# Third attention's first head pair in four score banks, first feed-forward's ranks for the second half from column sums, and two K pieces moved behind it

### What is the reference?

```python
# first feed-forward: each of 8 experts takes its cap = 64 likeliest of 256 rows
scores = jnp.einsum('BTC,CE->BTE', x, gate_w)
probs = jax.nn.softmax(scores, axis=-1)
top_p, top_idx = jax.lax.top_k(jnp.transpose(probs, (0, 2, 1)), cap)
xin = jnp.take_along_axis(x[:, None, :, :], top_idx[..., None], axis=2)
h = jax.nn.gelu(jnp.einsum('BElC,ECH->BElH', xin, w1), approximate=False)
y = jnp.einsum('BElH,EHC->BElC', h, w2) * top_p[..., None]
out = jnp.zeros((B, T, C), x.dtype).at[b_idx, top_idx].add(y)
# third attention: 16 heads of 64
xn = _layernorm(x, ln_gamma, ln_beta)
q = (xn @ w_q).reshape(B, SQ, NUM_HEADS, DIM_HEAD)
k, v = jnp.split(context @ w_kv, 2, axis=-1)          # each reshaped to 16 heads
sim = jnp.einsum('bqhd,bkhd->bhqk', q * SCALE, k)
out = jnp.einsum('bhqk,bkhd->bqhd', jax.nn.softmax(sim, axis=-1), v)
return (out.reshape(B, SQ, INNER) @ w_out + b_out) * jnp.tanh(gate[0])
```

### What was edited?

The count for the second half of the rows goes over that half's 128 columns only. What half 1 loses to half 0 is taken from the flags of half 0: eight matmuls of these flags with a column of ones give, for every row of half 1, how many rows of half 0 were not ahead of it, and one VectorE instruction turns 128 minus that into ranks. Two of eight K pieces (6 and 7) are projected behind the feed-forward, in the norm and at the opening of the second attention, where filler matmuls stood, in other banks, and their 16-bit copies on GpSimd come after the second attention's. In the third attention the second half of the first pair's scores has two banks of its own, `sides`, and the eviction of the third query bank comes ahead of the first row copy.

```diff
@@ -574,11 +574,14 @@
 
-    def tensor(self, pe, project_values=None, beside=None):
+    def tensor(self, pe, project_values=None, beside=None, first=None):
         c, s, lead = self.core, self.s, self.lead
...
             pe.wait_ge(*signal)
-        keep_warm(c, pe, c.ps[0], 3)
+        if first is None:
+            keep_warm(c, pe, c.ps[0], 3)
+        else:
+            first(pe)
         self.leading(pe, 0)
@@ -1048,14 +1051,14 @@
         self.gate = Gate(core, 0, norm, core.ps[0])
-        super().__init__(core, "ffn0", {"later": 1 + QC, "rows": len(ROW_BANKS), "ranked": QC, "hot": QC, "hotw": QC, "xg_mm": 1, "xg_cp": 1,
+        super().__init__(core, "ffn0", {"later": 1 + QC, "rows": len(ROW_BANKS), "ranked": 3, "lost": 1, "one16": 1, "hot": QC, "hotw": QC, "xg_mm": 1, "xg_cp": 1,
                                         "back_tr": QC, "back_cp": QC, "up": PAIRS, "gelu": PAIRS, "hT": PAIRS, "hT_cp": PAIRS, "down": PAIRS,
...
         self.later = core.pbuf[:, 6144:6144 + QC * S].rearrange("p (q t) -> p q t", q=QC)
-        self.rank = self.gate.rank
+        self.rank, self.one16 = self.gate.rank, self.sb("one16", [P, 1], BF16)
         self.beaten = core.pbuf[:, 2560:2560 + QC * EXPERTS * S // 2].bitcast(BF16).rearrange("p (q e t) -> p q e t", q=QC, e=EXPERTS)
@@ -1086,7 +1089,13 @@
             ins.then_inc(s["rows"].sem, 1)
-        kv.tensor(pe, (2, 3, 4, 5))
+        kv.tensor(pe, (2,))
+        pe.wait_ge(*s["one16"].at(1))
+        pe.wait_ge(*s["ranked"].at(1))
+        for e in range(EXPERTS):
+            ins = pe.matmul(c.ps[4][:, e:e + 1], self.beaten[:, 0, e, P:S], self.one16[:, :], start=True, stop=True)
+        ins.then_inc(s["lost"].sem, 1)
+        kv.tensor(pe, (3,))
 
@@ -1094,9 +1103,9 @@
             if q == 0:
-                kv.tensor(pe, (6,))
+                kv.tensor(pe, (4,))
         ins.then_inc(s["xg_mm"].sem, 1)
-        kv.tensor(pe, (7,))
+        kv.tensor(pe, (5,))
         pe.wait_ge(*s["xg_cp"].at(1))
@@ -1147,10 +1156,10 @@
         fetch_table(c, act, ACT.Gelu)
-        kv.scalar(act, (6,))
+        kv.scalar(act, (4,))
         act.wait_ge(*s["xg_mm"].at(1))
         act.activation(self.xg, c.ps[1][:, :], ACT.Copy).then_inc(s["xg_cp"].sem, 1)
-        kv.scalar(act, (7,))
+        kv.scalar(act, (5,))
         for p in range(PAIRS):
@@ -1164,6 +1173,7 @@
         s = self.s
+        pool.memset(self.one16[:, :], 1.0).then_inc(s["one16"].sem, 1)
         pool.memset(self.later[:, :, :], 1.0).then_inc(s["later"].sem, 1)
@@ -1182,22 +1192,31 @@
             bank, e = ROW_BANKS[n][0], ROW_BANKS[n][1][k]
-            return dve.scalar_tensor_tensor(out=self.beaten[:, q, e, :], in0=self.later[:, q, :], scalar=self.gate.we[:, q, e:e + 1],
-                                            in1=c.ps[bank][:, k * S:k * S + S], op0=ALU.mult, op1=ALU.is_lt, accum_out=self.rank[:, q, e:e + 1])
-        for n in range(2):
-            dve.wait_ge(*s["rows"].at(n + 1))
-            for k in range(len(ROW_BANKS[n][1])):
-                for q in range(QC):
-                    count(n, k, q)
+            at = slice(q * P, S)
+            return dve.scalar_tensor_tensor(out=self.beaten[:, q, e, at], in0=self.later[:, q, at], scalar=self.gate.we[:, q, e:e + 1],
+                                            in1=c.ps[bank][:, k * S + q * P:k * S + S], op0=ALU.mult, op1=ALU.is_lt,
+                                            accum_out=self.rank[:, q, e:e + 1])
+
+        def one_hot(q):
+            dve.tensor_tensor(self.hot[q], over(c.iota[:, 0:CAP], EXPERTS), bc_last(self.rank[:, q, :], CAP), ALU.is_equal
+                              ).then_inc(s["hot"].sem, 1)
+        dve.wait_ge(*s["rows"].at(1))
         for q in range(QC):
-            for n in range(2, len(ROW_BANKS)):
+            count(0, 0, q)
+        for q in range(QC):
+            for n in range(1, len(ROW_BANKS)):
                 dve.wait_ge(*s["rows"].at(n + 1))
...
             dve.wait_ge(*s["ranked"].at(q + 1))
-            dve.tensor_tensor(self.hot[q], over(c.iota[:, 0:CAP], EXPERTS), bc_last(self.rank[:, q, :], CAP), ALU.is_equal
-                              ).then_inc(s["hot"].sem, 1)
+            if q == 0:
+                one_hot(0)
+        dve.wait_ge(*s["lost"].at(1))
+        dve.scalar_tensor_tensor(out=self.rank[:, 1, :], in0=self.rank[:, 1, :], scalar=float(P), in1=c.ps[4][:, 0:EXPERTS],
+                                 op0=ALU.add, op1=ALU.subtract).then_inc(s["ranked"].sem, 1)
+        dve.wait_ge(*s["ranked"].at(3))
+        one_hot(1)
 
@@ -1221,14 +1240,14 @@
         self.banks = banks
-        self.k_banks = [core.ps[i] for i in (1, 2, 3, 2, 3, 2, 3, 5)]
+        self.k_banks = [core.ps[i] for i in (1, 2, 3, 2, 3, 5, 7, 4)]
 
...
         for p in pieces:
-            if 3 <= p <= 6:
+            if p in (3, 4):
                 pe.wait_ge(*s["ev"].at(p - 1))
@@ -1239,7 +1258,8 @@
         for i in units:
-            pe.wait_ge(*s["ev"].at(HP + i - int(i > 1)))
+            if i > 0:
+                pe.wait_ge(*s["ev"].at(HP + i - int(i > 1)))
             k, half = divmod(i, 2)
@@ -1257,10 +1277,10 @@
 
-    def gpsimd(self, pool):
-
-        c, s = self.core, self.s
-        for p in range(HP):
+    def gpsimd(self, pool, pieces):
+
+        c, s = self.core, self.s
+        for p in pieces:
             pool.wait_ge(*s["ev"].at(p + 1))
@@ -1357,23 +1377,31 @@
 
+    def score_banks(self, i):
+
+        return self.sides if i == 1 else self.scored
+
     def scores(self, pe, p, hf):
...
         i = 2 * p + hf
+        banks = self.score_banks(i)
+        if i == 1:
+            pe.wait_ge(*s["q_full"].at(4))
         if hf == 0:
...
             r = slice(DW * k, DW * k + DW)
-            wait(pe, s["exped"], 2 * i + k - 1)
-            pe.matmul(self.scored[k][:, :], self.minus[r, :], over(self.rows[r, p % 2, :], 2), start=True, stop=False, skip_group_check=True)
+            if i >= 2:
+                pe.wait_ge(*s["exped"].at(k + 1 if i == 2 else 2 * i + k - 1))
+            pe.matmul(banks[k][:, :], self.minus[r, :], over(self.rows[r, p % 2, :], 2), start=True, stop=False, skip_group_check=True)
         for kk in range(2):
...
                 r = slice(DW * k, DW * k + DW)
-                ins = pe.matmul(self.scored[k][:, kk * S:kk * S + S], c.ks2[r, p, kc * P:kc * P + P], self.qs2[r, p, :], start=False, stop=True,
+                ins = pe.matmul(banks[k][:, kk * S:kk * S + S], c.ks2[r, p, kc * P:kc * P + P], self.qs2[r, p, :], start=False, stop=True,
                                 skip_group_check=True)
@@ -1381,7 +1409,7 @@
         if half == 0:
-            pe.wait_ge(*s["exped"].at(4 * p + 2))
+            pe.wait_ge(*s["exped"].at(4 * p + (2 if p else 4)))
             wait(pe, s["un"], p - 1)
@@ -1485,18 +1513,17 @@
                 act.wait_ge(*s["s2"].at(4 * p + 2 * hf + k + 1))
-                act.activation(self.pT[p % 2][:, k, 2 * hf:2 * hf + 2, :], self.scored[k][:, :].rearrange("p (k q) -> p k q", k=2),
+                act.activation(self.pT[p % 2][:, k, 2 * hf:2 * hf + 2, :], self.score_banks(2 * p + hf)[k][:, :].rearrange("p (k q) -> p k q", k=2),
                                ACT.Exp).then_inc(s["exped"].sem, 1)
...
             self.leading_queries(act, b)
-            if b < 2:
-                self.queries(act, b)
+            self.queries(act, b)
         act.wait_ge(*s["zeroed"].at(3))
...
             exponentials(p, 0)
-            if p < 2:
-                self.queries(act, p + 2)
+            if p == 1:
+                self.queries(act, 3)
             exponentials(p, 1)
@@ -1843,7 +1870,7 @@
         kv3 = NarrowKV(c, 3, B45, at1.s2_done)
-        at1.bank_waits, at1.late_waits = [], [kv3.s["k_ev"].at(1), kv3.s["v_cp"].at(1)]
+        at1.bank_waits, at1.late_waits = [], [kv3.s["k_ev"].at(1), kv3.s["v_cp"].at(1), kv2.s["ev"].at(HP)]
         n3 = Norm(c, "norm3", B45, again=float(np.finfo(np.float32).eps), gain=c.cols[:, COLS["lnw"]:COLS["lnw"] + 1])
@@ -1974,10 +2001,11 @@
                 by_head(pool.tensor_copy, c.wk[3], c.attn_w[3][:, 1, :]).then_inc(c.w_turned.sem, 1)
-                kv2.gpsimd(pool)
+                kv2.gpsimd(pool, range(6))
                 n2.gpsimd(pool)
...
                 at1.gpsimd(pool)
+                kv2.gpsimd(pool, (6, 7))
                 n3.gpsimd(pool)
@@ -2007,6 +2035,10 @@
                 n7.gpsimd(pool)
+
+            def opening(pe):
+                pe.wait_ge(*kv3.s["k_ev"].at(1))
+                kv2.tensor(pe, (7,))
 
@@ -2032,10 +2064,11 @@
                 kv3.tensor_v(pe)
-                n2.tensor(pe, (c.ps[7], 3))
-                keep_warm(c, pe, c.ps[7], 3)
+                kv2.tensor(pe, (6,))
+                n2.tensor(pe)
+                keep_warm(c, pe, c.ps[6], 3)
                 at1.project(pe)
-                at1.tensor(pe, beside=lambda eng, i: kv2.tensor_v(eng, (i,)))
+                at1.tensor(pe, beside=lambda eng, i: kv2.tensor_v(eng, (i,)), first=opening)
```

(6 more changed lines are left out.)

### Where does the old version spend its time?

The page is one execution under the profiler, slowest core; times in us unless marked ns, Lnnn a source line. Parts: engine busy times, 40 slices in busy tenths (PEclk is TensorE's granted clock), DMA queues, the critical chain, the costliest instruction groups (busy, mean ns, idle before and its releaser), DMA issues.

```text
span 330.4 us, 6294 instructions; the slowest of 8 cores (329.1 to 330.6 us)
## 1 busy us (share of the span) xinstructions
PE 312.5 (95%) x2330; PEld 188.7 (57%) x2330; DVE 208.5 (63%) x586; ACT 168.6 (51%) x348; POOL 83.3 (25%) x148
## 2 busy tenths in 40 slices
PE   8899999999999999999998899999899999899986
PEld 2244446547334448989955455656689934344464
DVE  3989944944687735544447598786422159996543
ACT  2467764451588854333464544342444435676352
POOL 5500141290210102000020775750480031000000
PEclk9999999999999999999999999999999999999999
DMA  7689994038980163000077000000700000000000
GB/s 171 135 153 338 354 289 148 1 77 175 245 254 2 35 115 77 0 3 0 0 269 242 2 0 2 0 2 0 231 4 2 1 0 2 0 2 3 0 0 16
DMA packets 10689, 27.67 MB, mean 84 GB/s; under 512 B 1627, under 2 KB 5284, under 8 KB 10276
## 3 DMA queue, kind: packets, MB, share of 16 engines
q1 hardware_dynamic: 10228, 26.44, 28.8%
q10 hardware_dynamic: 432, 0.85, 1.1%
HBM read 25.79 MB, written 1.44 MB: 82 GB/s over the span
## 4 chain that ended last, share of the span: by engine, by line
PE 73%; DVE 9%; issue 8%; ACT 4%; POOL 2%; POOLq 0%; DVEq 0%; ACTq 0%
PE ps L961 12%; PE ps L976 9%; PE ps L509 5%; PE ps L528 5%; PE ps L1376 4%; PE ps L1393 3%; PE ps L495 3%; PE ps L481 3%; PE ps L114 2%; PE ps L1233 2%; DVE junk L722 2%; PE ps L1244 2%; PE ps L456 2%; PE ps L446 2%; PE ps L1371 1%
## 5 line engine op out<-in xcount | busy, mean ns | idle before, releaser
L722 DVE CUSTOM_DVE_ANT_0 junk<-ps,masks 128x512 bf16<-128x512 f32 x64 | 41.2, 687 | 6.3 <-PE ps L481 5.7
L961 PE MATMUL ps<-xn,weights_a 128*128 128x256 f32 x186 | 43.0, 380 | 0.0
L677 ACT ACTIVATE pbuf<-ps 128x512 f32<-128x512 f32 x64 | 35.9, 596 | 7.2 <-PE ps L509 6.8
L961 PEld LDWEIGHTS ps<-xn,weights_a 128*128 128x128 f32 x186 | 34.1, 190 | 4.0
L509 PE MATMUL ps<-qs,ks 98*128 98x256 bf16 (+1 forms) x192 | 30.3, 273 | 0.6 <-ACT qs L660 0.2
L1488 ACT ACTIVATE pbuf<-ps 128x512 f32<-128x512 f32 x32 | 17.4, 595 | 24.6 <-PE ps L1376 24.6
L528 PE MATMUL ps<-pbuf,vs 128*9 128x256 f32 x384 | 27.9, 381 | 0.6 <-ACT pbuf L677 0.3
L1534 DVE TENSOR_REDUCE mx<-ps 128x1 f32<-128x512 f32 x32 | 20.6, 685 | 12.0 <-PE ps L1344 11.9
L995 ACT ACTIVATE pbuf<-ps,cols 128x256 f32<-128x256 f32 x32 | 15.1, 474 | 24.7 <-PE ps L961 22.9
L677 ACT ACTIVATE pbuf<-sc 128x512 f32<-128x512 f32 x32 | 20.0, 630 | 11.0 <-DVE sc L732 11.0
L1035 DVE SCALAR_TENSOR_TENSOR xs<-ps,gate_we,xs 128x128 f32<-128x128 f32 x32 | 9.9, 347 | 24.2 <-PE ps L976 23.9
(11 more groups left out here) (257 smaller groups left out, 575.8 us busy)
## 6 DMA issues: line engine op xcount, KB each, us to landing
weights_a<-in_ffn_w SPq DMA_DIRECT2D x8, 512.0 KB, 11.0
weights_a<-in_ffn_w SPq DMA_DIRECT2D x2, 2048.0 KB, 13.6
ks<-k_slots SPq DMA_DIRECT2D x6, 384.0 KB, 8.0
wide<-in_wide_w SPq DMA_DIRECT2D x1, 2048.0 KB, 20.0
weights_b<-in_ffn_w SPq DMA_DIRECT2D x4, 512.0 KB, 24.3
weights_a<-in_ffn_w1a SPq DMA_DIRECT2D x4, 512.0 KB, 10.0
weights_a<-in_ffn_w1b SPq DMA_DIRECT2D x4, 512.0 KB, 11.1
k_slots<-kparts SPq DMA_DIRECT2D x9, 128.0 KB, 3.4
```

Of the source, the lines that this page charges most:

```text
L677: act.activation(c.pT[g % 2][:, n % GROUP, 2 * hf:2 * hf + 2, :], scores, ACT.Exp).then_inc(s["exped"].sem, 1)
L722: dve.tensor_tensor_reduce(c.junk[:, k, :], c.ps[2 * (u % 2) + k][:, :], other[q], 1.0, -3.4e38, ALU.add, ALU.max, c.mx[:, q, n:n + 1]).th ...
L961: ins = pe.matmul(c.ps[i % 4][:, g * S:g * S + S], w[:, e, f * P:f * P + P], c.xnT[:, :], start=True, stop=True)
```

### How long did it take before?

| | before |
|---|---|
| median of 3 runs | 332.77 us |
| the profiled execution, its own time | 333.29 us |
| its span on the slowest core | 330.4 us |
| spans of the 8 cores | 329.1 to 330.6 us |
| TensorE busy | 312.5 us, 95% |
| VectorE busy | 208.5 us, 63% |
| ScalarE busy | 168.6 us, 51% |
| GpSimd busy | 83.3 us, 25% |
| chain that ended last: TensorE, VectorE, issue, ScalarE | 73%, 9%, 8%, 4% |

### Faster or slower?

The edit hardly moved the run time (-0.34%).

| | before | after |
|---|---|---|
| median of 20 runs each, taken together | 333.70 us | 332.24 us |
| ratio of the times | | 0.9966 (95% interval 0.9952 to 0.9979) |
| spans of the 8 cores in the profiled execution | 329.1 to 330.6 us | 328.2 to 329.2 us |
| TensorE, VectorE, ScalarE, GpSimd busy | 312.5, 208.5, 168.6, 83.3 us | 311.1, 208.2, 168.4, 83.8 us |

The kernel is faster by 0.34%, or 1.1 us of 333.7 (0.7 to 1.6 us by the interval). The median before includes two executions of 355.15 and 374.40 us in a slower state, which the ratio leaves out.

What follows compares the result with a forecast made beforehand. The kernel was taken as one long chain passing between engines, with another wait right behind each one removed. Routing 0.2 plus third attention 0.75 gave 0.95 us off 332.77, or 331.8 us, range 330.9 to 332.7.

Steps and rivals of the forecast that it cites:

- two places: Where TensorE waits for others: routing, gain 0.2 us, and the third attention, gain 0.75 us; 0.95 us in all.
- Third attention: First pair's scores: with banks of their own, the next row copy (181.77) comes about 0.75 us earlier, and everything after follows.
- The step: Third attention: TensorE needs a lead and about 1.3 us after 178.46, so ScalarE starts near 179.95 instead of 180.80.
- The ranking: Routing, up to the second one-hot matrix on VectorE: shorter counts, less waits for rows and correction, net gain 0.2 us.
- The failed term: Routing: TensorE hands out comparison rows at 0.48 us per expert; VectorE waits, first one-hot only about 0.35 us earlier.
- The time of the half counts: Routing on VectorE: about 0.27 us a step against 0.40; eight such counts save 1.0 us of VectorE time.
- the correction with its waits: Routing: the correction of half 1's ranks with its semaphore adds about 0.25 us.
- The moved K pieces: They replace filler of almost the same length and ScalarE has room for their evictions: nothing, give or take 0.1 us.
- The fear for the other side: Short counts cost nearly full, routing 0.5 us longer, VectorE swallows third attention's head start: 333.3 us; slower by over 0.3%: 0.09.

### Why the prediction came out right, and where its terms were off

The forecast was 331.8 us against 332.77, a gain of 0.95 us in two places and nothing between them. Measured are a gain of 0.34% (interval 0.21% to 0.48%), or 1.1 us, and 1.53 us in the trace between two fixed points that enclose all that was changed. The direction and both places held. Both sizes were too small, the ranking's by more than half, and the forecast did not see that the ranking's gain hangs on the moved pieces.

That the time came out as near as 0.4 us (332.24 against 331.8) is in part luck. The forecast counted from 332.77 us, the median of three runs, and twenty give 333.70; from there a gain of 0.95 us makes 332.75. The starting point was too low and the gain too small, and the two errors offset each other.

**The main cause of the measured outcome** is the third attention's first pair of heads. With four score banks, TensorE makes the pair's second half of scores while ScalarE takes the first half's exponentials; the copy of the next pair's rows comes 3.58 us after the first score matmul instead of 4.56, and nothing gives the 0.98 us back. With that part alone the kernel measured 0.9966 of before (0.9947 to 0.9985), and its trace is 0.97 us shorter. Without it, and all else changed, the kernel measured 0.9979 (0.9963 to 0.9995), and its trace is 0.55 us shorter. The rest is the ranking.

**Third attention, forecast 0.75 us, measured 0.98.** The step said that TensorE needs a lead and about 1.3 us behind the first scores, so that ScalarE starts 1.49 us after them. It started 1.33 us after them: the leading scores, the row matmuls and the scores follow one another without gaps, and their durations in the rows overlap (starts at 176.98, 177.84, 178.06 and 178.28, end at 179.31). That start is 1.01 us earlier than before, where 0.85 was forecast. The forecast then took off another 0.1 us on the way to the row copy without a reason given, and only 0.03 was lost there (1.00 us from the exponentials to the copy against 0.97). The head start lives on because VectorE still idles before its next maxima, as said, but with less to spare than it seems: 0.17 us before the first maxima that follow (0.72 before the change) and 0.87 before the next (1.29). That it is the banks and not the query eviction taken out of the middle was shown by keeping the eviction early with the old banks: the copy came at 4.56 us again, as ScalarE idled 1.22 us in place of 0.73.

**The ranking, forecast 0.2 us, measured 0.56.** The failed term is the pace at which TensorE hands out comparison rows. It was put at 0.48 us for an expert, from 3.84 us for eight, and the first one-hot matrix was therefore to come only 0.35 us earlier. It came 0.62 us earlier. VectorE's batches of two experts started 0.90 us apart, so an expert takes 0.45 us, and eight take 3.60: the rest of the 3.84 us is the tail of the last matmul, once and not eight times (a single matmul of this shape is recorded with 0.27 us elsewhere in the trace, and the eight for two experts fill 0.90 us, 0.11 each). VectorE waited 0.33 us in all for rows (0.15, 0.09 and 0.09), where the forecast had left about 0.6. By our estimate the pace explains about 0.2 of that difference (three waits, each 0.06 us longer at 0.48 us for an expert); where the rest of it came from, the forecast does not show. The time of the half counts was right (0.27 us a step against 0.40), and the correction with its waits cost about 0.2 us, near the 0.25 forecast; first to second one-hot became 0.06 us longer, against 0.15 forecast. Over the whole ranking this adds up: eight counts each 0.14 us shorter are 1.10, less 0.33 of waits for rows, less 0.2 for the correction, which leaves 0.57 us at the second one-hot matrix.

The Trainium skill's page "Vector Engine (DVE) Microarchitecture Reference", section 5.2 "Measured stream behaviour on trn2", gives a slope of 1.0417 ns for a column. By it, 128 columns fewer are an estimated 0.133 us. This case's trace agrees: the step fell from 0.40 to 0.27 us.

**The moved K pieces, forecast nothing, measured nothing by themselves, but a condition of the ranks' gain.** With full counts and the pieces moved, the gathering of the routed rows was as late as before (first up-projection 10.78 us after the first comparison row). With short ranks and all eight pieces beside the ranking, it came at 11.35 us, and the kernel measured 0.9995 of before (0.9975 to 1.0015). TensorE takes its matmuls in the written order: the second matrix was ready at 63.88 us, but TensorE was still in the first gather and had a piece of 0.86 us ahead of the second, which started at 65.18. It had had almost no time to spare before the change either: the piece ahead of the second gather let it start at 64.22 us, with the matrix ready at 64.10. The column sums, with their wait for the counts of the first half, were added on top. The forecast counted the pieces only as filler exchanged for filler and did not see this. In the changed kernel their matmuls took the place of fillers of nearly their length, and the stretch from the up-projection to the third attention stayed at 111.13 us.

**The fear for the other side** was that short counts would cost nearly what long ones do, and that VectorE would swallow the third attention's head start. Neither holds: 0.27 us a step against 0.40, and 0.97 us kept from the first score to the next norm.

That the whole time gained 1.1 us and the trace 1.53 is within the interval (1.53 us are 0.9954 of 333.7, and the interval starts at 0.9952), so no loss has to be looked for. Nor does the trace show one: from the first comparison row to the end of the span, the cores at full clock with an ordinary last store need 272.4 to 272.5 us, against 273.9 to 274.0 before. The last section describes two things that move single executions by a microsecond.

### What carries over to other kernels?

Where a producer waits for a consumer to free a buffer only in the opening of a pipeline, look for buffers that its later stages own but do not use yet: two banks lent for one step, one of them freed by an earlier eviction, gave 0.98 us here, and the opening's gain was kept whole to the end of the stage. When an engine's work is shortened, look next at what stands ahead of its consumer in the consumer's own written order: the same shorter ranks gained 0.56 us with two projections moved away and lost 0.57 us with them in place. A pace worked out as a stretch's duration over its count is too slow by the tail of the last instruction; take it from the starts of two like instructions.

The Trainium skill's page "Perfetto Trace Analysis", section "Matmuls", says that independent matmul groups should rotate through different PSUM banks, so that the eviction of one overlaps the matmuls of the next. The trace agrees, with 0.98 us for one such step.

### What did the runs show of the hardware?

The stretches repeat far better than the whole time. From the first comparison row to the norm behind the third attention, the eight cores of one execution differ by 0.02 to 0.05 us in 175, while the first comparison row itself starts anywhere between 55.15 and 56.39 us before the change (and at 58.29 us on one core of one experiment, whose granted clock was 0.91 over the first 20 us). A gain of 0.3% is safer to read between two fixed points of a trace than from medians.

Behind that norm, most cores need 98.9 to 99.2 us to their end, and a few need 100.0 to 100.3. The traces show two reasons.

The first is a dip of the granted clock, on core 4 before the change and on cores 4 and 6 after it; their mean clock over the whole span is 0.995. These are lines of the windows view of the kernel before, cores 4 and 6, whose first comparison rows start 0.02 us apart (stretch, length, busy time of PE, PEld, DVE, ACT, POOL, then the granted clock, the DMA share and GB/s). Core 4:

```profile
278.00:281.00 3.00, 1.90 (x19) 0.78 (x18) 3.00 (x10) 1.58 (x4) 0.40 (x2) 1.00 0.00 0
281.00:284.00 3.00, 3.00 (x13) 1.05 (x17) 2.36 (x7) 1.68 (x3) 0.40 (x2) 0.50 0.00 0
```

Core 6:

```profile
278.00:281.00 3.00, 1.84 (x18) 0.81 (x18) 3.00 (x9) 1.58 (x4) 0.40 (x2) 1.00 0.00 0
281.00:284.00 3.00, 2.70 (x23) 1.18 (x25) 3.00 (x9) 2.36 (x5) 0.40 (x2) 1.00 0.00 0
```

From 281 to 284 us core 4 was granted 0.50, the lower level of 1.2 GHz, and 13 matmuls are recorded where core 6 has 23; VectorE and ScalarE behind it did less as well. On either core TensorE had been busy for under two of the three microseconds ahead. So a less busy stretch came just before the fall, but the same stretch brought no fall on core 6: what decides between them, these traces do not show. The dip costs about 1.2 us (100.2 to 100.3 us instead of 99.0 behind the norm). It comes with either kernel and is common: after the change, 18 of 20 executions had at least one core with a mean clock of 0.996 or less.

The second is the last store to memory. On core 0 after the change it took 2.8 us from issue to landing, and 1.7 or 1.8 on the other seven; that core needs 100.0 us behind the norm. Two cores of the kernel with the K pieces back, at a mean clock of 1.000, had stores of 2.7 and 3.0 us and need 100.0 and 100.2. These three are the only ones among the 56 cores traced; why their stores took longer stays open.

Since the metric is the slowest core, one such core is worth about as much as the whole change.
